# Attention plus sparse feed-forward: four column groups for the values product, GpSimd sums for the denominators, adding DMAs for the keys' remainders

## The chip, the cores and the metric

One Trainium2 chip, a program on all 8 cores (two dies of four). Two cores share a batch; each has every second query. The metric is the device time of the slowest core in microseconds (us). There is no communication between cores.

## The reference

```python
x = x + tanh(g_xattn) * attention(layernorm(x), ctx, ctx)     # x (4,512,512), ctx (4,1601,512), 16 heads of 32
x = x + tanh(g_ffn) * ffn(layernorm(x))
# attention: softmax(q k^T / sqrt(32)) v, causal from the right: key k is seen by query q if k <= q + 1601 - 512
# ffn: h = silu(x w_gate) * (x w_up); of every 4 neighbours of h the 2 largest stay; h w_down      (512 -> 2048 -> 512)
```

## The kernel before

A core has 256 queries and 1601 keys. Heads are worked in eight **pairs** (`u`), and the keys in 13 tiles of 128 (`kt`), the last of 65. Tiles go two at a time: a pair has seven **steps** (`STEPS`), the last with one tile. The causal mask cuts columns from tile 9 on: tiles 9 to 12 have 225, 161, 97 and 33 of the 256 query columns.

TensorE's order is written out by hand. For each step it computes the two tiles' scores for both heads (`score`, L919), adds the mask (`hide`, L929), computes two or three chunks of the scores once more with the queries on the partitions (`score_max`, L894), from which VectorE reads row maxima for a later pair, and multiplies the tiles of the step before with the values (`values`, L941). ScalarE takes exp of each tile from PSUM into a ring of six tiles (`probs`, L601). A step 3 also transposes the finished output of the pair before (`turn_o`, L955), after which VectorE divides, scales and adds it to `x_sb` (`add_attention`, L700 to L707). A step 5 ends with `max_row` (L903), which waits for VectorE's joined maxima (`join_max`, L691).

Scores use a rounded part (hi) and a remainder (lo) stacked on 97 partitions: `k_stack` holds k_hi, k_hi, k_lo and a row of ones, `q_stack` holds q_hi, q_lo, q_hi and the negated maximum. For pairs 0 to 3 ScalarE rounds straight into `k_stack` (`round_first`, L553) and GpSimd subtracts to make lo (`split_first`, L338). For the key groups 2 and 3 (pairs 4 to 7) ScalarE rounds `kT_raw` into `kT_hi` (`round_k`, L533) at pair 1, tiles 10 and 12, and pair 3, tiles 5 and 7; GpSimd makes `kT_lo` (`rest_k`, L445); then SyncE copies 12 slices with DMAs into `k_stack` (`fill_stack`, L386), six for the first pair of the group and six for the second. TensorE waits for the first six (`wait_stack`) before the first chunk of pair 4, which stands in step 6 of pair 2, and before the first chunk of pair 6, in step 6 of pair 4.

Weights of the feed-forward: four early pieces are rounded by ScalarE in pairs 4 to 7 (L576) and split by GpSimd (L438). Later pieces are written negated by ScalarE (L579), and a GpSimd DMA that adds (L474) makes the remainder.

At the start the chunks of pair 0 alternate with one matmul of zeros each (`keep_warm`, L962), and wait for `k3_lo_ready` and `q_lo_ready`.

```python
for hh in range(2):
    last = pe.matmul(ps_o[u % 2][64 * hh:64 * hh + VW, q0:SQ], v_ones[0:K, g % 2, kt, 2 * (u % 2) + hh, 0:VW],
                     probs[0:K, e % P_RING, hh, q0:SQ], start=kt == 0, stop=kt == KT - 1, skip_group_check=True)
```

`VW` is 33: the 33rd column of `v_ones` is one, so the denominators come out with the values.

Of the kernel before, what the change touches and what calls it, by code (L numbers as in the profile page):

```python
# [26 lines left out]
P = 128  # L27
# [10 lines left out]
FIRST_PAIRS = 4  # L38
W_SLOTS = 8
EARLY_SLOTS = 4  # L40
ADDED_LO = (6, 7, 8, 9, 10, 11)


def build(nc, SK, x, k3, kT, v, consts, g_xattn, g_ffn, w_gate, w_up, w_down, out):
# [51 lines left out]
    TURN_O_STEP, ADD_STEP, STATS_STEP, ROW_STEP = 3, 3, 4, JOIN_STEP  # L96
    COPY_O_TILE, ROW_TILE = 1, STEPS[ROW_STEP][-1]
# [29 lines left out]
    with ExitStack() as es, ExitStack() as attention, ExitStack() as ffn:  # L127
# [42 lines left out]
        xn3 = att_sb("xn3", [P, QT, HG, 3, HD])  # L170
# [4 lines left out]
        oT = att_sb("oT", [64 + VW, SQ])  # L175
# [62 lines left out]
        k3_lo_ready = sem("k3_lo_ready")  # L238
# [8 lines left out]
        k_lo_ready = sem("k_lo_ready")  # L247
# [13 lines left out]
        pv_done = sem("pv_done")  # L261
        o_copied = sem("o_copied")
# [89 lines left out]
        EARLY_PERIOD = PAIRS - EARLY_SLOTS  # L352
        EARLY = {(EARLY_PERIOD + q, kt): (q, n) for q in range(EARLY_SLOTS) for n, kt in enumerate((3, 5, 7, 9))}

# [76 lines left out]
        def _(pool):  # L431
            def split_lo(q):
                hi, lo = w_slot(q)
                for n in range(4):
                    s = slice(W_PART * n, W_PART * n + W_PART)

                    pool.wait_ge(w_hi_ready, 4 * q + n + 1)
                    pool.tensor_tensor(lo[:, s], w_raw(q)[:, s], hi[:, s].bitcast(F32), ALU.subtract  # L438
                                       ).then_inc(w_lo_pool, 1)

            def rest_k(g, half):
                a, b = HALVES[half]

                pool.wait_ge(k_hi_ready, 2 * later(g) + half + 1)
                pool.tensor_tensor(kT_lo[:, a:b], kT_raw[:, later(g), a:b], kT_hi[:, a:b].bitcast(F32), ALU.subtract  # L445
                                  ).then_inc(k_lo_ready, 1)

            def split_pair(r):
                for i, part in enumerate(FIRST_PARTS):
                    if part[0] == r:  # L450
                        split_first(pool, i)
# [5 lines left out]
            split_pair(0)  # L457
            pool.wait_ge(k3_lo_ready, parts_until(0, 1, SK))
# [698 lines left out]
```

## Time and profile before

| | us |
|---|---|
| median of 3 runs | 219.08 (218.58 to 221.59) |
| the profiled execution, its time | 218.26 |
| its span, slowest core (core 3) | 216.2 |
| spans of the 8 cores | 212.6 to 216.2 |
| TensorE busy in the span | 199.0 (92%) |
| VectorE, ScalarE, GpSimd busy | 134.8, 127.7, 70.4 |

The time of the execution is 2.1 us more than its span. In the profile PE is TensorE's matmuls, PEld its weight loads, DVE VectorE, ACT ScalarE, POOL GpSimd and SP SyncE; L941 is line 941 of the kernel before. Matmuls are pipelined, so a busy PE is not one at its peak.

### The profile page before, as it was taken

The numbers are of one execution on the slowest core, as the hardware profiler recorded it, in microseconds if no ns is written. First come the engines' busy times: TensorE is split into PE (matmuls) and PEld (weight loads), VectorE is DVE, ScalarE is ACT, GpSimd is POOL, SyncE is SP. The second block draws the span as 40 slices with busy tenths as digits, with TensorE's granted clock in tenths as the row PEclk, the third lists the DMA queues.
The fourth block names the chain that finished last, engine by engine and source line by source line (L and its number), as shares of the span: only waits on it lengthen the run. The fifth ranks groups of instructions, "written<-read, shape, count | busy, mean of one in ns | idle before, by whom it ended". The sixth has DMA issues, their size and how long they took to land.

```text
span 216.2 us, 3755 instructions; the slowest of 8 cores (212.6 to 216.2 us)
## 1 busy us (share of the span) xinstructions
PE 199.0 (92%) x1389; PEld 143.5 (66%) x1389; DVE 134.8 (62%) x342; ACT 127.7 (59%) x252; POOL 70.4 (33%) x58
## 2 busy tenths in 40 slices
PE   5369789999999999999999999999998969999995
PEld 2044355665666656666666655499997959998884
DVE  2758996378675776757666221927397395586723
ACT  2067378686844856658766695129983986953100
POOL 9189959095600050622606344000110110110000
PEclk9967999999999999999999999999999996999999
DMA  5879969599999629940000000996889999398002
GB/s 144 214 211 341 241 175 203 140 280 286 365 271 234 206 46 206 214 164 0 0 3 0 0 3 0 270 303 244 326 164 276 267 221 215 70 199 177 2 0 97
DMA packets 8042, 36.63 MB, mean 169 GB/s; under 512 B 1484, under 2 KB 2892, under 8 KB 5720
## 3 DMA queue, kind: packets, MB, share of 16 engines
q1 hardware_dynamic: 6584, 29.58, 47.3%
q0 software_dynamic: 864, 6.29, 15.0%
q10 hardware_dynamic: 576, 0.53, 1.0%
q8 instruction: 11, 0.18, 0.3%
q14 instruction: 7, 0.06, 0.1%
HBM read 29.74 MB, written 0.52 MB: 140 GB/s over the span
## 4 chain that ended last, share of the span: by engine, by line
PE 69%; DVE 15%; ACT 9%; DMA 4%; issue 1%; SPq 0%
PE ps_o L941 20%; PE ps_max L894 13%; PE ps_s L919 11%; PE ps_o L1064 9%; PE ps_max L1047 5%; DMA k_raw<-k 4%; PE ps_s L1047 4%; ACT w_late_hi L576 3%; DVE xn L505 2%; DVE max_part L682 1%; PE ps_o L962 1%; ACT k_stack L553 1%; DVE kept L804 1%; PE ps_m L903 1%; ACT w_early_hi L576 1%
## 5 line engine op out<-in xcount | busy, mean ns | idle before, releaser
L601 ACT ACTIVATE probs<-ps_s 128x512 f32<-128x512 f32 (+4 forms) x98 | 48.2, 530 | 28.1 <-PE ps_s L929 13.8
L682 DVE TENSOR_REDUCE max_part<-ps_max 128x1 f32<-128x512 f32 (+1 forms) x80 | 49.3, 646 | 20.6 <-PE ps_max L894 20.0
L941 PE MATMUL ps_o<-probs,v_ones 128*33 128x256 f32 (+4 forms) x416 | 48.9, 353 | 0.0
L894 PE MATMUL ps_max<-k_stack,q_stack 96*128 96x512 f32 (+2 forms) x112 | 45.6, 440 | 1.2 <-DVE q_stack L663 0.9
L338 POOL TENSOR_TENSOR k_stack<-k_raw,k_stack 32x512 fp32r<-32x512 f32 (+4 forms) x25 | 31.5, 1284 | 13.8 <-ACT k_stack L553 13.6
L919 PE MATMUL ps_s<-q_stack,k_stack 97*128 97x256 f32 (+1 forms) x196 | 33.0, 286 | 0.1
L941 PEld LDWEIGHTS ps_o<-probs,v_ones 128*33 128x33 f32 (+1 forms) x416 | 19.5, 110 | 19.1 <-issue 4.4
L438 POOL TENSOR_TENSOR w_early_lo<-w_early_raw,w_early_hi 128x512 fp32r<-128x512 f32 x16 | 20.4, 1277 | 33.7 <-ACT w_early_hi L576 33.7
L894 PEld LDWEIGHTS ps_max<-k_stack,q_stack 96*128 96x128 f32 x112 | 20.9, 198 | 15.0 <-issue 4.9
L919 PEld LDWEIGHTS ps_s<-q_stack,k_stack 97*128 97x128 f32 (+1 forms) x196 | 27.7, 185 | 3.5 <-ACT probs L601 1.5
L553 ACT ACTIVATE k_stack<-k_raw 96x512 fp32r<-96x512 f32 (+4 forms) x25 | 15.3, 626 | 8.5 <-DMA k_raw<-k 8.5
L576 ACT ACTIVATE w_early_hi<-w_early_raw 128x512 fp32r<-128x512 f32 x32 | 20.2, 631 | 0.0
L679 DVE CUSTOM_DVE_ANT_0 hidden_out<-ps_max,consts_sb 128x322 f32<-128x322 f32 (+1 forms) x32 | 14.5, 454 | 8.0 <-PE ps_max L894 7.8
L962 PE MATMUL ps_o<-warm 128*128 128x512 bf16 x33 | 13.1, 487 | 2.3 <-DVE ps_o L655 2.3
L445 POOL TENSOR_TENSOR kT_lo<-kT_raw,kT_hi 128x1024 fp32r<-128x1024 f32 (+1 forms) x4 | 7.0, 1763 | 19.8 <-ACT kT_hi L533 19.8
L1047 PE MATMUL ps_max<-xT_hi,w_late_hi 128*128 128x256 f32 x32 | 9.7, 304 | 3.0 <-DVE silu L816 3.0
L474 POOL DMA_DIRECT2D w_early_lo<-w_down x4 | 3.5, 863 | 27.0 <-ACT w_early_lo L579 27.0
L1064 PE MATMUL ps_o<-w_early_lo,kept_hi 128*128 128x512 f32 (+1 forms) x32 | 12.0, 376 | 0.0
L1064 PE MATMUL ps_o<-w_early_hi,kept_hi 128*128 128x512 f32 (+1 forms) x32 | 12.0, 376 | 0.0
L1064 PE MATMUL ps_o<-w_early_hi,kept_lo 128*128 128x512 f32 (+1 forms) x32 | 12.0, 376 | 0.0
L816 DVE SCALAR_TENSOR_TENSOR silu<-silu,ps_max 128x512 f32<-128x512 f32 x8 | 5.5, 686 | 8.5 <-ACT silu L634 8.5
L647 ACT ACTIVATE mag<-hid 128x512 f32<-128x512 f32 x8 | 5.0, 627 | 8.9 <-DVE hid L826 8.9
(129 smaller groups left out, 371.3 us busy)
## 6 DMA issues: line engine op xcount, KB each, us to landing
k_raw<-k SPq DMA_DIRECT2D x8, 600.8 KB, 9.2
w_early_raw<-w_down SPq DMA_DIRECT2D x4, 1024.0 KB, 7.9
w_early_lo<-w_down POOLq DMA_DIRECT2D x4, 1024.0 KB, 9.7
v_ones<-v SPq DMA_DIRECT2D x4, 858.0 KB, 12.0
k_stack<-kT_hi SPq DMA_DIRECT2D x16, 200.2 KB, 4.4
w_early_raw<-w_gate SPq DMA_DIRECT2D x2, 1024.0 KB, 15.1
w_early_raw<-w_up SPq DMA_DIRECT2D x2, 1024.0 KB, 17.8
w_late_raw<-w_gate SPq DMA_DIRECT2D x2, 1024.0 KB, 10.1
```

Source lines behind the costliest of these rows:

```text
L338: eng.tensor_tensor(lo, k3_raw[2 * HD:3 * HD, r % 2, hh, a:b], lo.bitcast(F32), ALU.subtract).then_inc(k3_lo_ready, 1)
L438: pool.tensor_tensor(lo[:, s], w_raw(q)[:, s], hi[:, s].bitcast(F32), ALU.subtract).then_inc(w_lo_pool, 1)
L553: act.activation(k_stack[0:3 * HD, 2 * r + hh, a:b], k3_raw[:, r % 2, hh, a:b], ACT.Copy).then_inc(k3_hi_ready, 1)
L576: act.activation(hi[:, s], w_raw(q)[:, s], ACT.Copy).then_inc(w_hi_ready, 1)
L601: act.activation(probs[0:K, e % P_RING, :, q0:SQ], score_bank(u, kt)[0:K, :].rearrange("p (h q) -> p h q", h=2)[:, :, q0:SQ], ACT.Exp, sca ...
L682: dve.tensor_reduce(part, bank[:, 0:w], AX.X, ALU.max).then_inc(max_read, 1)
L894: pe.matmul(bank[:, 0:w], q_stack[0:3 * HD, 2 * u + hh, P * t:P * t + P], k_stack[0:3 * HD, slot(2 * u + hh), a:a + w], start=True, stop=T ...
L919: last = pe.matmul(bank[0:K, SQ * hh:SQ * hh + SQ], k_stack[:, slot(h), P * kt:P * kt + K], q_stack[:, h, :], start=hh == 0, stop=hh == 1 ...
L941: last = pe.matmul(ps_o[u % 2][64 * hh:64 * hh + VW, q0:SQ], v_ones[0:K, g % 2, kt, 2 * (u % 2) + hh, 0:VW], probs[0:K, e % P_RING, hh, q0 ...
L962: pe.matmul(bank[:, :], warm[:, 0:P], warm[:, :], start=True, stop=True)
L1047: last = pe.matmul(bank[n % 2][:, SQ * mm:SQ * mm + SQ], w[:, c, 2 * d + mm, :], xx[:, c, :], start=mm == 0 and c == 0 and k == 0, stop=mm ...
L1064: last = pe.matmul(bank[:, 0:b - a], x[:, j, m, P * t:P * t + P], w[:, m, a:b], start=j == first and m == 0 and k == 0, stop=j == JB - 1 a ...
```

## The change

1. **Values.** Both tiles of a step and both heads go to four groups of 32 output partitions (tile i and head hh to `64 * i + 32 * hh`), with 32 weight columns each, the two tiles interleaved in one `values(u, step)`.
2. **Denominators.** GpSimd adds the two tiles of probabilities of steps 0 to 5 into `sums` or the unused `xn` (`add_probs`); TensorE multiplies these with ones in three groups per pair (`denominators`), after steps 4 and 6 and in `finish_values`, and the last tile by itself. Exp of a tile now also waits until the ring slot's old tile was summed. The output has 128 partitions and 512 columns: `copy_o` copies all, `turn_o` makes four transposes, and VectorE sums the two partial denominators, inverts, multiplies by the gate and adds eight pieces of 32 columns to `x_sb`.
3. **Remainders by adding DMAs.** For pairs 0 to 3 ScalarE writes k_hi, k_hi, -k_hi (a column of signs as scale) and a GpSimd DMA adds the raw keys (`add_first`). For groups 2 and 3 ScalarE writes `kT_lo` as the negated copy in a second pass and one adding DMA of the whole group follows (`add_k`), after GpSimd's sums of pair 1 step 5 and of pair 3 step 4. Weight pieces 0 and 1 get the same (`add_w`); pieces 2 and 3 are still split by GpSimd, between its sums. ScalarE's early roundings start in pair 2.
4. **Start.** Maxima of pair 0 use only hi times hi (32 rows instead of 96) and do not wait for remainders; scores of pair 0 wait for them.

```diff
+HI_ONLY = 1
+SUMS = 6
-ADDED_LO = (6, 7, 8, 9, 10, 11)
+ADDED_LO = (0, 1, 6, 7, 8, 9, 10, 11)
+POOL_LO, VECTOR_LO = (2, 3), (4, 5)
+    DEN_AT = {4: 0, 6: 1}
-        EARLY = {(EARLY_PERIOD + q, kt): (q, n) for q in range(EARLY_SLOTS) for n, kt in enumerate((3, 5, 7, 9))}
+        EARLY_AT = [(2, 2), (2, 6), (2, 10), (3, 10)] + [(u, kt) for u in range(4, PAIRS) for kt in (3, 7, 10)]
+        POOL_AT = {(1, 5): ("k", 2), (3, 4): ("k", 3), (3, 5): ("w", 0), (5, 2): ("w", 1)}
+        POOL_AT.update({at: ("part", (POOL_LO[i // 4], i % 4)) for i, at in enumerate(
+            [(5, 4), (5, 5), (6, 2), (6, 4), (6, 5), (7, 2), (7, 4), (7, 5)])})
             def fill_stack(g):
                 sp.wait_ge(k_hi_ready, 2 * later(g) + 2)
-                sp.wait_ge(k_lo_ready, 2 * later(g) + 2)
+                sp.wait_ge(k_lo_added[later(g)], 16)
+            def add_first(h):
+                r, hh = h // 2, h % 2
+                pool.wait_ge(k3_hi_ready, parts_until(r, hh, SK))
+                pool.dma_start(k_stack[2 * HD:3 * HD, h, :], k3[r, 2 * HD:3 * HD, hh, :], accum_op=ALU.add
+                               ).then_inc(k3_lo_added[h], 16)
+            def add_k(g):
+                pool.wait_ge(k_neg_ready, 2 * later(g) + 2)
+                pool.dma_start(kT_lo[:, :], kT_v[g], accum_op=ALU.add).then_inc(k_lo_added[later(g)], 16)
+            def add_probs(u, step):
+                first, second = STEPS[step]
+                a, b, to = q_start(first), q_start(second), sum_slot(u, step)
+                pool.wait_ge(exp_done, KT * u + second + 1)
+                if group >= 2:
+                    pool.wait_ge(sums_used, group - 1)
+                if b > a:
+                    pool.tensor_copy(to[:, :, a:b], one[:, :, a:b])
+                pool.tensor_tensor(to[:, :, b:], one[:, :, b:], two[:, :, b:], ALU.add).then_inc(probs_summed, 1)
+                for step in range(SUMS):
+                    add_probs(u, step)
+                    if u + 2 < FIRST and step in (2, 4):
+                        add_first(2 * u + 4 + step // 4)
+                    if (u, step) in POOL_AT:
+                        ...
+                act.activation(kT_lo[:, a:b], kT_raw[:, later(g), a:b], ACT.Copy, scale=-1.0).then_inc(k_neg_ready, 1)
+                        if step < SUMS:
+                            act.wait_ge(probs_summed, SUMS * freed + step + 1)
+                for part in range(2):
+                    for t in range(QT):
+                        for hh in range(2):
+                            last = dve.scalar_tensor_tensor(xs, o[:, t, part, hh, :], weight[:, t, hh:hh + 1], xs,
+                                                            ALU.mult, ALU.add)
+                if u < HI_ONLY and n in (0, 1, 2, NCH - 1):
+                    pe.wait_ge(k3_hi_ready, parts_until(u, hh, a + w))
+                elif HI_ONLY <= u < FIRST and n == 0:
+                    pe.wait_ge(k3_lo_added[2 * u + hh], 16)
+                rows = HD if u < HI_ONLY else 3 * HD
+            def values(u, step):
+                for i, kt in enumerate(tiles):
+                    for hh in range(2):
+                        at, K, q0 = 64 * i + HD * hh, key_rows(kt), q_start(kt)
+                        last = pe.matmul(ps_o[u % 2][at:at + HD, q0:SQ], v_ones[0:K, g % 2, kt, 2 * (u % 2) + hh, 0:HD],
+                                         probs[0:K, (KT * u + kt) % P_RING, hh, q0:SQ], ...)
+            def denominators(u, group):
+                pe.wait_ge(probs_summed, SUMS * u + 2 * group + 2)
+                for i in range(2):
+                    for hh in range(2):
+                        last = pe.matmul(ps_o[u % 2][at:at + HD, SQ + q0:], ones_v[:, :],
+                                         sum_slot(u, 2 * group + i)[:, hh, q0:], ...)
```

## Rows read from the trace of the kernel before

**Rows 1.** Page, part 2: busy tenths in 40 equal slices of the span.

```profile
PE   5369789999999999999999999999998969999995
PEclk9967999999999999999999999999999996999999
```

**Rows 2.** Table by stage, one pair each; the first line names the columns.

```profile
core 3: us, PE busy (x) PEld busy (x) DVE busy (x) ACT busy (x) POOL busy (x), PEclk, DMA share, GB/s
25.29:40.95 15.66, 14.14 (x105) 8.78 (x104) 11.38 (x24) 10.86 (x24) 10.40 (x10) 1.00 0.79 183
...
56.10:69.72 13.62, 13.62 (x105) 8.54 (x105) 8.97 (x26) 7.12 (x15) 2.09 (x2) 1.00 1.01 292
...
123.30:133.89 10.59, 10.54 (x89) 6.44 (x89) 1.54 (x5) 8.27 (x18) 5.09 (x4) 1.00 0.01 2
```

**Rows 3.** Timeline, TensorE, from 85.30: first to 85.36, then to 85.60 (start, us, what).

```profile
85.33 0.41 PE L941 MATMUL ps_o<-probs,v_ones 128*33 128x256 f32 x2
...
85.33 0.63 PE L941 MATMUL ps_o<-probs,v_ones 128*33 128x256 f32 x4
```

**Rows 4.** Groups by line and form: xcount, busy us, mean ns, idle before.

```profile
L941 PE MATMUL ps_o<-probs,v_ones 128*33 128x256 f32 x288 | 38.9, 386 | 0.0
...
L1047 PE MATMUL ps_s<-xT_hi,w_early_hi 128*128 128x256 f32 x32 | 8.9, 283 | 0.0
```

**Rows 5.** Timeline, TensorE, pair 4: a values step between two chunks.

```profile
85.12 0.28 PE L894 MATMUL ps_max<-k_stack,q_stack 96*128 96x256 f32 x1
85.33 1.06 PE L941 MATMUL ps_o<-probs,v_ones 128*33 128x256 f32 x8
86.32 0.50 PE L894 MATMUL ps_max<-k_stack,q_stack 96*128 96x512 f32 x1
```

**Rows 6.** Timeline, VectorE, pair 2 (start, us, what, idle before and its releaser).

```profile
62.54 0.18 DVE L700 RECIPROCAL den_inv<-ps_m 128x4 f32<-128x4 f32 x1 [0.37 <-PE ps_m L955]
...
66.03 0.42 DVE L679 CUSTOM_DVE_ANT_0 hidden_out<-ps_max,consts_sb 128x256 f32<-128x256 f32 x1 [0.74 <-PE ps_max L894]
```

**Rows 7.** Lines L438 and L707: duration ns min/median/max.

```profile
L438 POOL TENSOR_TENSOR w_early_lo<-w_early_raw,w_early_hi x16: 1267/1278/1286, 86.8 to 131.7; 128x512 fp32r<-128x512 f32 x16
...
L707 DVE SCALAR_TENSOR_TENSOR x_sb<-att,tanhs,x_sb x8: 351/352/1264, 48.9 to 135.3; 128x128 f32<-128x128 f32 x8
```

**Rows 8.** Timeline: how keys of group 2 reach TensorE (ACT, SP and its landing, PE).

```profile
55.34 0.68 ACT L533 ACTIVATE kT_hi<-kT_raw 128x578 fp32r<-128x578 f32 x1
...
58.27 1.18 SPq L386 DMA_DIRECT2D k_stack<-kT_hi  x2
...
62.36 1.03 SPq L386 DMA_DIRECT2D k_stack<-kT_lo  x1
DMA to landing us min/median/max: 5.3/5.5/5.7
...
68.10 0.71 PE L894 MATMUL ps_max<-k_stack,q_stack 96*128 96x512 f32 x2
```

**Rows 9.** The same for group 3 (SP, its landing, PE).

```profile
78.87 1.13 SPq L386 DMA_DIRECT2D k_stack<-kT_hi  x2
...
82.64 0.97 SPq L386 DMA_DIRECT2D k_stack<-kT_lo  x1
DMA to landing us min/median/max: 4.3/4.3/4.3
...
95.35 0.71 PE L894 MATMUL ps_max<-k_stack,q_stack 96*128 96x512 f32 x2
```

**Rows 10.** Line L474, adding DMAs of 1024 KB issued at 186.2 and 191.3.

```profile
DMA to landing us min/median/max: 8.8/9.4/9.9
```

**Rows 11.** Timeline of the start (PE, DVE).

```profile
13.41 0.79 PE L894 MATMUL ps_max<-k_stack,q_stack 96*128 96x512 f32 x1 [0.86 <-DVE q_stack L663]
24.74 3.10 DVE L505 TENSOR_SCALAR xn<-x_sb,mv,root 128x384 f32<-128x384 f32 x2
27.89 0.66 PE L863 MATMUL ps_o<-consts_sb,xn 128*128 128x128 f32 x4 [1.44 <-DVE xn L505]
```

More of the change, by code:

```diff
@@ L169, in build @@
         kT_lo = att_sb("kT_lo", [P, SKP], F32R)
-        xn3 = att_sb("xn3", [P, QT, HG, 3, HD])
+        with ExitStack() as start:
+            xn3 = start.enter_context(nc.sbuf_tensor("xn3", [P, QT, HG, 3, HD], F32))
+        sums = att_sb("sums", [P, 2, 2 * SQ])
         qT_hi = att_sb("qT_hi", [P, G - 1, SQ], F32R)
@@ L246, in build @@
         k_hi_ready = sem("k_hi_ready")
-        k_lo_ready = sem("k_lo_ready")
+        k_neg_ready = sem("k_neg_ready")
+        k_lo_added = [sem(f"k_lo_added{i}") for i in range(2)]
         q_turned = sem("q_turned")
@@ L316, in later, with sum_slot @@
             return g - FIRST // 2
+        GROUPS = SUMS // 2
+        def sum_slot(u, step):
+            ring = (xn, sums)[(GROUPS * u + step // 2) % 2]
+            return ring[:, step % 2, :].rearrange("p (h q) -> p h q", h=2)
         def wait_stack(eng, g, r):
@@ L431, in _, with split_lo @@
         def _(pool):
-            def split_lo(q):
+            def split_lo(q, n):
                 hi, lo = w_slot(q)
[L434 to L451, printed above, removed]
+                s = slice(W_PART * n, W_PART * n + W_PART)
+                pool.wait_ge(w_hi_ready, 4 * q + n + 1)
+                pool.tensor_tensor(lo[:, s], w_raw(q)[:, s], hi[:, s].bitcast(F32), ALU.subtract
+                                   ).then_inc(w_lo_pool, 1)
+            def add_first(h):
[3 more added lines that the diff above has]
+                               ).then_inc(k3_lo_added[h], 16)
@@ new lines, in add_probs @@
+            def add_probs(u, step):
+                first, second = STEPS[step]
+                a, b, to = q_start(first), q_start(second), sum_slot(u, step)
+                one, two = (probs[:, (KT * u + kt) % P_RING, :, :] for kt in STEPS[step])
+                group = GROUPS * u + step // 2
+                pool.wait_ge(exp_done, KT * u + second + 1)
[4 more added lines that the diff above has]
+                pool.tensor_tensor(to[:, :, b:], one[:, :, b:], two[:, :, b:], ALU.add).then_inc(probs_summed, 1)
@@ L893, in score_max @@
                     pe.wait_ge(max_read, c - M_BANKS + 1)
-                pe.matmul(bank[:, 0:w], q_stack[0:3 * HD, 2 * u + hh, P * t:P * t + P],
-                          k_stack[0:3 * HD, slot(2 * u + hh), a:a + w], start=True, stop=True).then_inc(max_scored, 1)
+                rows = HD if u < HI_ONLY else 3 * HD
+                pe.matmul(bank[:, 0:w], q_stack[0:rows, 2 * u + hh, P * t:P * t + P],
+                          k_stack[0:rows, slot(2 * u + hh), a:a + w], start=True, stop=True).then_inc(max_scored, 1)
             def max_row(u):
@@ L930, in hide @@
                           ).then_inc(s_ready, 1)
-            def values(u, kt):
-                e, K, q0, g = KT * u + kt, key_rows(kt), q_start(kt), u // 2
-                pe.wait_ge(exp_done, e + 1)
-                if kt == 0:
+            def values(u, step):
+                g, tiles = u // 2, STEPS[step]
+                pe.wait_ge(exp_done, KT * u + tiles[-1] + 1)
+                if step == 0:
                     pe.wait_ge(v_loaded[g % 2], 16 * (g // 2 + 1))
@@ L953, in turn_o @@
                     pe.wait_ge(x_added, u)
-                for t in range(QT):
-                    last = pe.transpose(ps_m[:, P * t:P * t + 64 + VW], oT[:, P * t:P * t + P],
-                                        ident[0:64 + VW, 0:64 + VW])
+                for i in range(2):
+                    for t in range(QT):
+                        at = QT * P * i + P * t
+                        last = pe.transpose(ps_m[:, at:at + P], oT[:, at:at + P], ident)
                 last.then_inc(o_turned, 1)
@@ L1003, in _ @@
                     if step >= 1:
-                        for kt in STEPS[step - 1]:
-                            values(u, kt)
+                        values(u, step - 1)
+                        if step in DEN_AT:
+                            denominators(u, DEN_AT[step])
                     elif u >= 1:
-                        for kt in STEPS[-1]:
-                            values(u - 1, kt)
+                        finish_values(u - 1)
                     for pair, i in chunks[-1:]:
```

141 lines of the change are left out of this document (86 added, 55 removed).

## The prediction

> **What bounds the kernel now.** I read the busy slices first. TensorE's row shows nines from about 38 us to the end of attention near 134 [rows 1]. The table by stage says it in numbers, one pair a line: pair 2 takes 13.62 us with TensorE busy all of it, ScalarE 7.12, VectorE 8.97 and GpSimd 2.09; pair 0 takes 15.66 with ScalarE at 10.86; pair 7 takes 10.59 with ScalarE at 8.27 [rows 2]. Pairs 3 to 5 are like pair 2. So in attention a microsecond taken from TensorE is a microsecond won, until a wait of its own in-order queue takes its place. The feed-forward, from 140 us on, isn't touched. The third view is the path of the keys of groups 2 and 3 to TensorE [rows 8, 9], as the change moves every part of it.
>
> **Values product.** An fp32 matmul shows as two records. One of 256 columns lasts 386 ns, while a single-pass one of 256 lasts 283 [rows 4]. The 0.103 between them is the streaming of 256 columns once more (256 at 2.4 GHz are 0.107), so an fp32 pass streams two cycles a column, about 0.214 us. Eight of them end in 1.06 us [rows 5] and not in 8 x 0.214 = 1.7: two start together at 85.33, and with the next two the group lasts 0.22 longer [rows 3]. Two column groups do run at once. If four do, a step of two tiles needs 0.43 instead of 0.86. Per pair the columns were 9 x 256 + 225 + 161 + 97 + 33 = 2820; they become 5 x 256 + 161 + 33 = 1474 for the values and 3 x 256 + 33 = 801 for the denominators. 545 columns less at 1.67 ns (0.43/256) are 0.91 us per pair. Against it the turned output: two transposes of 97 columns become four of 128. The four of 128 at 27.89 end in 0.66 [rows 11], a lone one's 0.3 and three times 0.11, two cycles a column again. So 0.17 of streaming becomes 0.43. Net 0.65 us per pair, **-4.6 us** in pairs 0 to 6. The number of switches between full-width and narrow matmuls stays, as denominators stand next to values. That four groups run at once isn't in the trace; if they don't, rival D holds.
>
> **What gives that back in the pairs.** VectorE's part after the turn was a reciprocal (0.18 [rows 6]), a product and an add (0.352 [rows 7]), some 0.85; now it is a reduce, a reciprocal, a multiply and eight adds of 32 columns, eleven operations at 0.18, the reciprocal's price, 2.0 or 1.2 us more. Before, it stood idle 0.74 us before the last chunk of step 4 [rows 6]; TensorE now comes to `max_row` 1.5 us sooner, so the slack is about used up. GpSimd now runs sums of 1.28 us each [rows 7], six a pair, some 7.3 us. The add of L707 lasted 351 ns seven times and 1264 once, in pair 1, when GpSimd was subtracting [rows 7]: VectorE can be held up for one GpSimd instruction. The new multiply that makes `weight` reads and writes SBUF, like L505, which took 1.55 us for 384 columns at 24.74 while GpSimd worked [rows 11]. ScalarE gets about 1.6 us of negating copies in pairs 1 and 3 (two halves, the shorter 0.68 [rows 8]) and double roundings in pairs 2 to 5, where two of them in one step (2.1 us) outlast TensorE's step (about 1.8). Together I take **+2.5 us**, bounds 0 and +5.5.
>
> The Trainium skill, SBUF — State Buffer, section Summary: rules for kernel authors, says that when VectorE has two SBUF inputs (or a two-port mode) and GpSimd reads SBUF, the later one waits until the other is done. By that rule the 1264 would be the rule's case; the new adds have one input in PSUM and would escape it, and only `weight` would not, at up to 1.28 us a pair, which would be 7.7 over six pairs.
>
> **Keys of groups 2 and 3.** This is the largest term. Before: the second half of k_hi ends at 56.02, SyncE issues from 58.27, once GpSimd has lo, the sixth copy is issued at 62.36 and lands up to 5.7 later, at 68.06; TensorE's chunk that waits for it starts at 68.10 [rows 8]. There is no slack. It comes at +12.0 in the pair, as pair 4's at 95.35 does [rows 9], so it isn't late either. After: ScalarE adds 0.98 + 0.58 for the negated halves (to about 57.6); GpSimd, done with its sums of pair 1 by then, issues one DMA of 801 KB. The nearest rows are the adding DMAs of 1024 KB: 8.8 and 9.9 us from issue to landing [rows 10]. Scaled by size that is 6.9 to 7.7; the DMA engines are full at that time (share 1.01 [rows 2]), so I take 8, bounds 6.9 and 9.9. Lo is there at 65.7 instead of 58.27, +7.4. The copies then run without the weights beside them: group 3's six took 82.64 + 4.3 - 78.87 = 8.1 us [rows 9], group 2's 9.8, so 1.7 come back. TensorE stands at step 6 of pair 2 for **+5.7 us** (4 to 9), and everything behind it in its queue with it. Group 3: before, its six are there at 86.94, and the chunk is at 95.35 [rows 9], 8.4 of slack. After, the DMA is issued behind the sum of step 4 (tile 9 is exponentiated at about +10 in the pair, the sum ends at +12), so lo is there at about +20 instead of +9.2, 10.8 later: **+2 us** (0 to 5). Standing 5.7 us also costs clock: after the idle stretch of the start the third and fourth slice (10.8 to 21.6 us) show a clock of 0.6 and 0.7, half speed for some 7 of 10.8 us, though TensorE was at work again [rows 1]. Half speed over 4 us costs 2. **+2 us** (0 to 3). Head 7's adding DMA is issued at about +12.5 in pair 1 and wanted some 4.5 us later; 200 KB copies took up to 5.7 [rows 8]: **+0.5** (0 to 3).
>
> **Start.** TensorE's first chunk, at 13.41, waited for q's remainder, the last 0.86 of it idle [rows 11]; without it, 0.5 us sooner. But 14 chunks now use 32 rows of the array between matmuls on 128. The only change of shape that the trace prices is L894 to L941 and back: 0.10 and 0.10 us beyond the streaming, plus a weight load that isn't hidden (0.03 and 0.11) [rows 5], 0.35 a round. 14 rounds are 4.9, of which VectorE's 0.6 per chunk hides some once the clock is up: +2.0, bounds -0.5 (no price) and +4.9. The two normalizing operations no longer meet GpSimd's subtractions: the wait of 1.44 before L863 goes [rows 11]. Together **+0.6** (-1.9 to +4.9).
>
> The Trainium skill, TensorEngine Tiling (Array Packing), section Tiling Modes, says that changing the tiling mode, not merely the tile, drains the engine. Our rows show it for columns; with it the start costs the +2.0, without it -0.5.
>
> **Pair 7 and the end.** GpSimd has six sums and two parts of a weight before its last sum: 4 x 1.28 + 1.4 + 0.9 + 2 x 1.28 = 10.0 us, from the exp of tile 1 at +1.4. The last denominators come at +11.4, and end at +12.0 against 10.59: **+1.4** (-1.5 if GpSimd turns out quicker, to +2.5). After it, on the path: the copy of 512 columns instead of 256 (+0.2), the turns (+0.26), VectorE's +1.2: **+1.7** (0.9 to 2.5).
>
> **Sum.** -4.6 + 2.5 + 5.7 + 2 + 2 + 0.5 + 0.6 + 1.4 + 1.7 = +11.8. On the profiled execution's 218.26 that is **230 us**; its time is 0.8 below the median of the runs shown, 219.08.
>
> **Rivals.**
> - **A, the forecast (0.60):** TensorE waits for the keys of pair 4; 230 us, its own range 222 to 238.
> - **B, the adding DMA is in time (0.20):** if its landing took under about 2 us, or the copies went much faster, the terms 5.7 + 2 + 2 fall: 218.26 + 2.1 = 220 us. For it: the copies of group 3 ran quicker. Against it: no adding DMA in the trace landed under 8.8.
> - **C, faster (0.14):** TensorE's columns are all that counts. The mechanism is the four groups with nothing to give back: -4.6, start -1.9, pair 7 -1.5, the end +0.9, = -7.1, 211 us. It decides if group 2's lo lands before TensorE's step 6 less 8 us, and GpSimd's sums take under 1 us. For it: TensorE is busy all through pairs 2 to 6. Against it: the zero slack.
> - **D, four groups aren't at once (0.06):** if four streams share two places, a values step stays 0.86 and the denominators come on top at 0.86 each: 2.3 + 1.3 = 3.6 us a pair more than A, eight pairs 29 us, less the stalls that this hides: about 250 us. The trace shows two groups, never four.
>
> **How the numbers follow.** What a measurement here can tell is about 2%, 4.4 us: faster is under 214.7, slower over 223.5. A ends slower except for its lowest corner, B within, C faster, D slower: slower 0.66, same 0.20, faster 0.14. The range takes A and B with their bounds, 216 to 238, and leaves out C and D, 0.20.
>
> **What would show it.** Right, if TensorE has a gap of 4 to 9 us in step 6 of pair 2 that ends with a landing in `k_stack`, and a smaller one in pair 4; if a values step of 256 columns shrinks from 0.99 to about 0.56; if the pairs without gap take 13.0 to 13.6; if the clock falls in or behind the gap; if pair 7 ends on a sum of GpSimd. Wrong, if `kT_lo` lands within 3 us of its issue, if starts of four matmuls don't stand together, or if the first 14 chunks keep their pace.

## The result, and the profile after

The changed kernel takes 260.69 us (median of 4 runs, 259.69 to 261.63), the kernel before, run beside it, 218.83 us: the ratio is 1.193, 95% interval 1.186 to 1.199. The forecast was 230 us with a range to 238. The direction held; the size did not, by 31 us. Some executions of a kernel were in a slower state, among them the profiled ones of e7, e10 and e11, so the table of experiments gives the median of the others, its "kept" column, beside that of all.

The page of the profiled execution, core 6 of 8 (spans of the cores 243.0 to 259.7 us), busy tenths as in [rows 1]:

```profile
span 259.7 us, 4380 instructions; the slowest of 8 cores (243.0 to 259.7 us)
PE   6499899976992999982997999968899998899995
PEclk9855579999996557997696558997999999799999
```

TensorE's row still has most of its nines; the two slices with a 2 hold the two waits of the forecast. What differs most from [rows 1] is the row below: 5, 5, 5, 7 in the start, and again 6557, 7, 6, 655 in the middle of attention, where the kernel before has nines throughout. The table by stage, one pair a line, columns as in [rows 2]:

```profile
core 6: us, PE busy (x) PEld busy (x) DVE busy (x) ACT busy (x) POOL busy (x), PEclk, DMA share, GB/s
32.90:47.60 14.70, 14.06 (x122) 9.20 (x120) 8.93 (x22) 11.48 (x24) 8.44 (x10) 0.92 0.66 148
47.60:65.70 18.10, 14.16 (x138) 8.64 (x137) 11.22 (x35) 14.25 (x27) 9.39 (x12) 1.00 1.00 293
65.70:86.80 21.10, 15.19 (x134) 8.84 (x134) 10.35 (x34) 10.53 (x21) 7.83 (x9) 0.83 0.86 200
86.80:105.70 18.90, 18.87 (x135) 11.51 (x135) 10.46 (x33) 11.41 (x21) 8.33 (x10) 0.64 0.25 67
105.70:125.90 20.20, 14.85 (x134) 8.73 (x134) 10.94 (x33) 10.34 (x21) 7.81 (x9) 0.87 1.00 215
125.90:144.40 18.50, 16.82 (x135) 10.37 (x135) 11.94 (x33) 9.30 (x19) 10.59 (x11) 0.78 0.46 105
144.40:162.60 18.20, 18.15 (x131) 11.03 (x130) 9.25 (x31) 8.98 (x18) 9.06 (x9) 0.62 0.00 1
162.60:176.50 13.90, 11.38 (x138) 7.09 (x135) 2.72 (x13) 8.47 (x19) 12.65 (x14) 0.96 0.26 96
sum 143.60, PE 123.49 PEld 75.41 DVE 75.80 ACT 84.76 POOL 74.10; mean PE 15.44 PEld 9.43 DVE 9.48 ACT 10.60 POOL 9.26
```

The same table of the kernel before, core 3, up to the last turn (pairs 4 and 6, and the sum; pairs 0, 2 and 7 stand in [rows 2]):

```profile
83.20:96.80 13.60, 13.60 (x104) 8.52 (x104) 8.93 (x26) 9.19 (x19) 5.12 (x4) 1.00 0.82 199
110.40:123.20 12.80, 12.80 (x101) 7.98 (x100) 8.03 (x24) 9.19 (x19) 5.11 (x4) 1.00 0.00 1
sum 109.20, PE 106.87 PEld 66.72 DVE 68.14 ACT 74.75 POOL 45.97; mean PE 13.36 PEld 8.34 DVE 8.52 ACT 9.34 POOL 5.75
```

Two kinds of pair have grown. Pairs 1, 2, 4, 5 and 7 hold idle time of TensorE (18.10 against 14.16 busy in pair 1), and 2, 4 and 5 some half clock too. Pairs 3 and 6 have none, 18.87 busy of 18.90, and are 5 us too long because the granted clock is 0.64 and 0.62, i.e. the 1.2 GHz level over some 70% of them. That this is the clock and not more work is seen on core 5 of the same execution, whose pairs 3 and 6 ran at 2.4 GHz, and whose pair 2 ran mostly at 1.2:

```profile
62.70:81.50 18.80, 18.80 (x135) 11.41 (x135) 10.29 (x33) 10.56 (x21) 7.65 (x9) 0.65 0.87 197
81.50:95.10 13.60, 13.54 (x135) 8.12 (x135) 10.27 (x34) 11.24 (x21) 8.45 (x10) 1.00 0.48 117
132.20:145.50 13.30, 12.29 (x132) 7.47 (x131) 9.56 (x32) 8.89 (x18) 10.18 (x11) 1.00 0.00 0
```

So pair 3 costs 18.90 - 13.60 = 5.3 us for the clock alone, pair 6 4.9 (5.9 by its busy time, 18.15 - 12.29, as core 5 also waited 1.0 us in it). And at full clock a pair of the changed kernel is as long as before: 13.60 and 13.60, the last-but-one 13.30 and 12.80.

The account of the slowest cores, 216.2 to 259.7 us, +43.5: scores begin at 32.9 instead of 25.3, **+7.6**. TensorE idle between there and the last turn, 143.60 - 123.49 = 20.1 against 109.20 - 106.87 = 2.3, **+17.8**. TensorE busy 123.49 against 106.87, **+16.6**, and this is half clock, as the experiments show. The clock costs even a little more: e10, below, is busy for 106.07 us on a core with only some 4 us at half clock, worth 2, so the work itself is some 3 us less than before, and the clock takes some 19.5 us here (an estimate from these figures). Behind the last turn, 83.2 against 81.7, **+1.5**. What TensorE waited for on core 6 (line, releaser: us in total, times, longest), from 32.9 to 176.6:

```profile
PE ps_max L954 <- DMA k_stack<-kT_lo: 9.3, 2, 5.1
PE ps_max L954 <- DMA k_stack<-k: 2.7, 2, 2.3
PE ps_max L954 <- DVE max_part L732: 2.5, 2, 1.7
PE ps_o L1021 <- POOL sums L485: 1.5, 1, 1.5
PE ps_max L954 <- DVE max_part L729: 1.1, 1, 1.1
PE ps_m L1048 <- ACT oT L614: 0.8, 1, 0.8
```

The first line is the two waits of the forecast (pairs 2 and 4; the adding DMAs of 801 KB, line L466, landed 10.1 and 8.8 us after issue). The second is the adding DMAs of the two heads of pair 3 (line L460, issued at 55.4 and 61.1, landed 8.5 and 8.3 us later); the third VectorE, behind `weight`.

The values product does what it says. Timeline of core 5, pair 3 (start, us, what), first up to 84.12 as in [rows 3], then whole steps as in [rows 5]:

```profile
84.07 0.42 PE L1008 MATMUL ps_o<-probs,v_ones 128*32 128x256 f32 x4
...
84.07 0.64 PE L1008 MATMUL ps_o<-probs,v_ones 128*32 128x256 f32 x8
87.31 0.60 PE L1048 MATMUL ps_m<-consts_sb,oT 128*128 128x128 f32 x4
87.84 0.64 PE L1008 MATMUL ps_o<-probs,v_ones 128*32 128x256 f32 x8
```

Four records start together where two did. The eight records of a step (four fp32 matmuls, two records each) end in 0.64 instead of 1.06, and the next chunk starts 0.57 behind the step's start instead of 0.99: four column groups run at once.

### The profile page after: what moved, and what is told of

It is laid out like the page before. It is cut to its first block, busy times and chain, and to the rows that moved or that the text cites. A ratio compares the mean times of both kernels' runs of the same rounds, so it can differ in the third digit from the quotient of the medians.

```text
span 259.7 us, 4380 instructions; the slowest of 8 cores (243.0 to 259.7 us)
## 1 busy us (share of the span) xinstructions
PE 226.3 (87%) x1627; PEld 154.3 (59%) x1629; DVE 145.2 (56%) x409; ACT 138.8 (53%) x264; POOL 88.7 (34%) x97
## 4 chain that ended last, share of the span: by engine, by line
PE 53%; DMA 15%; DVE 12%; ACT 11%; issue 4%; SPq 3%; ACTq 0%; POOL 0%; POOLq 0%
PE ps_max L954 12%; PE ps_o L1156 8%; PE ps_s L984 7%; DMA kT_lo<-kT 7%; PE ps_o L1008 7%; DMA k_stack<-kT_lo 4%; DMA consts_sb<-consts 4%; PE ps_max L1139 4%; PE ps_o L1054 4%; PE ps_o L1021 3%; PE ps_s L1139 3%; SPq L402 3%; ACT w_late_hi L621 2%; ACT probs L649 2%; DVE x_sb L760 2%
## 5 line engine op out<-in xcount | busy, mean ns | idle before, releaser
L954 PE MATMUL ps_max<-k_stack,q_stack 96*128 96x512 f32 (+5 forms) x112 | 54.3, 514 | 15.5 <-DMA k_stack<-kT_lo 9.3
L954 PEld LDWEIGHTS ps_max<-k_stack,q_stack 96*128 96x128 f32 (+1 forms) x112 | 24.8, 236 | 43.4 <-DVE max_part L732 14.4
L984 PE MATMUL ps_s<-q_stack,k_stack 97*128 97x256 f32 (+1 forms) x196 | 40.4, 327 | 1.4 <-ACT probs L649 1.1
L485 POOL TENSOR_TENSOR xn<-probs 128x512 f32<-128x512 f32 (+2 forms) x24 | 27.9, 1164 | 31.1 <-ACT probs L649 16.3
L485 POOL TENSOR_TENSOR sums<-probs 128x512 f32<-128x512 f32 (+2 forms) x24 | 27.4, 1142 | 28.8 <-ACT probs L649 28.7
L1008 PE MATMUL ps_o<-probs,v_ones 128*32 128x256 f32 (+4 forms) x416 | 35.3, 400 | 0.3 <-ACT probs L649 0.2
L597 ACT ACTIVATE k_stack<-k_raw,signs 96x512 fp32r<-96x512 f32 (+4 forms) x25 | 17.6, 720 | 6.0 <-DMA k_raw<-k 5.9
L621 ACT ACTIVATE w_early_hi<-w_early_raw 128x512 fp32r<-128x512 f32 x32 | 20.1, 628 | 0.0
L1054 PE MATMUL ps_o<-warm 128*128 128x512 bf16 x32 | 16.4, 617 | 2.4 <-DVE ones_v L704 2.4
L1008 PEld LDWEIGHTS ps_o<-probs,v_ones 128*32 128x32 f32 (+1 forms) x416 | 9.4, 115 | 14.6 <-issue 6.8
L624 ACT ACTIVATE w_early_lo<-w_early_raw 128x512 fp32r<-128x512 f32 x24 | 14.9, 623 | 0.0
L760 DVE SCALAR_TENSOR_TENSOR x_sb<-ps_m,weight,x_sb 128x32 f32<-128x32 f32 x64 | 11.6, 245 | 0.6
## 6 DMA issues: line engine op xcount, KB each, us to landing
k_raw<-k SPq DMA_DIRECT2D x8, 600.8 KB, 15.9
v_ones<-v SPq DMA_DIRECT2D x4, 858.0 KB, 13.7
```

The lines of the kernel that those rows point to most:

```text
L485: pool.tensor_tensor(to[:, :, b:], one[:, :, b:], two[:, :, b:], ALU.add).then_inc(probs_summed, 1)
L597: act.activation(k_stack[0:3 * HD, 2 * r + hh, a:b], k3_raw[:, r % 2, hh, a:b], ACT.Copy, scale=signs[:, 0:1]).then_inc(k3_hi_ready, 1)
L621: act.activation(hi[:, s], w_raw(q)[:, s], ACT.Copy).then_inc(w_hi_ready, 1)
L760: last = dve.scalar_tensor_tensor(xs, o[:, t, part, hh, :], weight[:, t, hh:hh + 1], xs, ALU.mult, ALU.add)
L954: pe.matmul(bank[:, 0:w], q_stack[0:rows, 2 * u + hh, P * t:P * t + P], k_stack[0:rows, slot(2 * u + hh), a:a + w], start=True, stop=True) ...
L984: last = pe.matmul(bank[0:K, SQ * hh:SQ * hh + SQ], k_stack[:, slot(h), P * kt:P * kt + K], q_stack[:, h, :], start=hh == 0, stop=hh == 1 ...
```

## The experiments

All times are medians. The span is the median of the eight cores in the profiled execution, which is less swayed by one core whose clock fell once more than the others'. The last column is the kernel before, run beside each. The text goes by the kept figures.

| kernel | what it is | us, all runs | us, kept (how many) | span | before, kept |
|---|---|---|---|---|---|
| before | | 218.8 | 218.6 (3) | 215.3 | |
| after | the change | 260.7 | 260.7 (4) | 252.1 | 218.6 |
| e3_hi_only | before + 32-row start | 226.0 | 225.5 (3) | 221.8 | 219.6 |
| e8_add_k | before + adding DMAs for groups 2, 3 | 229.3 | 229.3 (3) | 225.2 | 217.5 |
| e9_add_k_fill | e8 + zero matmuls in the waits | 233.1 | 231.9 (2) | 227.8 | 218.3 |
| e12_gap | before + one gap of 0.9 us | 219.7 | 219.7 (3) | 215.2 | 218.3 |
| e1_fill | after + zero matmuls in the stack waits | 256.5 | 255.8 (2) | 246.7 | 219.6 |
| e4_warm32 | after, warm matmuls on 32 rows | 253.6 | 252.2 (1) | 243.4 | 219.6 |
| e2_sub_k | after, GpSimd subtracts groups 2, 3 | 248.9 | 247.5 (1) | 240.1 | 219.6 |
| e10_start_undone | e2 + start as before | 241.6 | 241.6 (1) | 230.6 | 218.3 |
| e5_no_adding | e10 + no adding DMA for any key | 249.3 | 248.0 (2) | 241.2 | 217.5 |
| e6_no_weight | e5 without the multiply | 246.7 | 246.7 (3) | 241.6 | 217.5 |
| e7_no_sums | e5 without denominators | 228.2 | 228.5 (3) | 220.0 | 217.5 |
| e11_start_no_sums | e10 without denominators | 235.6 | 230.9 (1) | 228.4 | 218.3 |

**What a fall of the clock costs: e1, e8, e9, e12.** The first experiment filled the two stack waits of the changed kernel:

```
+                if u in (4, 6) and i == 0:
+                    pe.wait_ge(max_read, c - M_BANKS + 1)
+                    keep_warm(ps_max[c % M_BANKS], FILL)      # FILL = 26
                 wait_keys(u, i)
```

> The kernel after, with 26 zero matmuls of 512 columns (5.6 us at full clock) put ahead of the two waits of TensorE for the copied keys (first chunk of pair 4 and of pair 6), where it stood idle 5.1 and 4.2 us. Theory: the idle stretch is what drops the clock, and the 20 us at half clock behind it are the larger part of what the waits cost. Then the fill keeps the clock up through both waits and the time falls by 10 to 20 us, to 241 to 251, though the waits themselves stay. Rival: the clock falls because four narrow matmuls at once count for less, whatever stands before; then the half-clock stretches stay and the time is 258 to 263. Second rival: the half clock costs little; same 258 to 263 but with a clock near 1.

Ratio 1.165 (1.150 to 1.179) against 1.193: some 6 us better, but short of the 10 to 20 us. On core 4 the clock was 1.00 in pairs 1 to 4 and pair 3 took 13.60, so the four narrow matmuls at once do not hold it down by themselves; on other cores other waits brought it down instead (half clock in attention 7 us on core 4, 33 on core 0). So the same two waits were then tried on the kernel before, where nothing else waits. e8 takes over that one part of the change (`add_k`, ScalarE's negated copies):

```
-                    rest_k(g, half)
+                    add_k(g)            # once per group
...
+                act.activation(kT_lo[:, a:b], kT_raw[:, later(g), a:b], ACT.Copy, scale=-1.0).then_inc(k_neg_ready, 1)
```

> The kernel before with one part of the change alone: adding DMAs make the remainders of key groups 2 and 3, with ScalarE's negated copies for them; two column groups, no sums, start as before. If a wait costs only itself: stack waits of about 5 us in pair 2 and 0 to 3 in pair 4, 223 to 227 us. If TensorE's clock then stays at half over 10 to 20 us of work behind each, as in the changed kernel: 229 to 237 us. If the clock comes back within 3 to 7 us here, where the matmuls are wide, 226 to 229 us, and the narrow matmuls of the change are what kept it down.

Ratio 1.052 (1.041 to 1.064), 229.3 us: at the lower edge of the second case. Waits, then the table by stage for pairs 2 and 3, and last the stretch at half clock by itself, cut where the wait ends, core 1:

```profile
PE ps_max L894 <- DMA k_stack<-kT_lo: 4.8, 1, 4.8
```

```profile
54.40:74.90 20.50, 15.55 (x104) 9.29 (x104) 9.27 (x26) 8.25 (x18) 1.01 (x1) 0.87 0.88 203
74.90:92.20 17.30, 17.30 (x104) 10.63 (x104) 8.81 (x25) 10.17 (x19) 0.87 (x1) 0.76 0.47 112
...
69.70:72.33 2.63, 0.00 (x1) 0.01 (x1) 0.00 (x0) 0.00 (x0) 0.00 (x0) 0.50 1.00 234
72.33:83.40 11.07, 11.07 (x47) 6.74 (x49) 5.35 (x11) 4.19 (x8) 0.00 (x0) 0.50 0.63 164
```

The clock falls inside the wait of 4.8 us and stays at half for 13.7 us, 11.1 of them with TensorE busy without a break (on the eight cores 10.2 to 13.7, of which 8.0 to 11.1 busy), in a kernel without the four groups. The two pairs take 37.8 us instead of 27.3 [before 13.7 + 13.6]: 4.8 is the wait, the other 5.7 nearly all the clock, as 11.1 us at half speed cost 5.5. e9 keeps the lateness and takes only the idleness away (30 zero matmuls ahead of each wait).

> The kernel before with adding DMAs for key groups 2 and 3 (as e8_add_k, 229.3 us, half clock for 10.2 to 13.7 us behind a wait of 4.3 to 6.6), and 30 matmuls of zeros (512 columns, single pass, some 6.4 us at full clock) put into TensorE's queue ahead of the stack waits of pairs 2 and 4. The data are late as before; TensorE is only not idle. If the half-clock stretch is what costs the second half of the loss: no half clock from 25 to 180 us, pair 3 back at 13.6 us, 223 to 227 us. If something else than the clock makes pairs 2 and 3 long (DMA traffic, ScalarE's negated copies): 228 to 231 us, with pair 3 still at 16 to 17 us.

Core 1 again:

```profile
55.00:75.80 20.80, 20.67 (x135) 11.72 (x135) 8.93 (x26) 8.23 (x18) 1.01 (x1) 1.00 0.84 209
75.80:89.40 13.60, 13.60 (x104) 8.52 (x104) 8.95 (x26) 9.95 (x19) 0.87 (x1) 1.00 0.55 131
```

No half clock on any core in these pairs, pair 3 back at 13.60, the two pairs 34.4 us: 3.4 less than e8, though the filling was longer than the wait. DMA traffic and ScalarE's copies are as in e8, so pair 3's 17.30 was the clock. The total missed its forecast (ratio 1.063, 1.052 to 1.074) because of the filling itself: pair 4, where e8 waited 0.4 us at most, got the same 6.4 us of it and took 20.0.

> The kernel before with one short gap of TensorE put in: in step 2 of pair 4 it waits, behind the scores and before the row-maxima chunks, for the exponential of the tile just scored, 0.8 to 1.6 us of idle TensorE. If so short a wait costs only itself: 219.5 to 221 us, no half clock. If it drops the clock for 7 us or more of work: 222 to 226 us and a half-clock stretch at about 90 to 110 us.

```
+                    if (u, step) == GAP_AT:      # (4, 2)
+                        pe.wait_ge(exp_done, KT * u + tiles[-1] + 1)
```

Core 1, waits and pair 4:

```profile
PE ps_max L895 <- ACT probs L602: 0.9, 1, 0.9
```

```profile
81.30:96.10 14.80, 13.86 (x104) 8.57 (x104) 8.91 (x26) 9.20 (x19) 5.10 (x4) 1.00 0.77 187
```

Ratio 1.007 (1.003 to 1.011). A lone gap of 0.9 us costs 1.2 us and no clock. In the changed kernel the third fall on core 6 (half clock from 137.8 us) began at the end of a wait of 1.7 us, with a wait of 4.2 us ending 15 us earlier. The length of a wait alone does not decide it. In the changed kernel cores 5 and 6 both waited 2.3 us for the same adding DMA of a head (until 60.8 and 64.0): core 5 went to half for 13.7 us, core 6 stayed at full clock. On core 4 a wait of 1.3 us (until 53.7) was enough for 3.4 us at half clock, from 55.1.

**The start: e3, e4.** e3 puts the start of the change alone into the kernel before: the 32-row maxima of pair 0, and with them their waits (the chunks no longer wait for the remainders, the first score does):

```
...
+                rows = HD if u < 1 else 3 * HD
-                pe.matmul(bank[:, 0:w], q_stack[0:3 * HD, 2 * u + hh, P * t:P * t + P],
+                pe.matmul(bank[:, 0:w], q_stack[0:rows, 2 * u + hh, P * t:P * t + P],
```

> The kernel before with one part of the change alone: maxima of pair 0 from hi times hi (32 rows), no wait for the remainders. Theory: each chunk on 32 rows between zero matmuls on 128 costs a change of shape, and at half clock more; scores of pair 0 begin 3 to 8 us later than the 25.3 of before, time 222 to 227. Rival: the late start in the kernel after comes from its DMAs and from ScalarE, not from the 32 rows: then this is 217 to 219.

Scores begin at 31.3 to 32.6 us instead of 22.4 to 25.3, half clock lasts 20.5 to 23.9 us instead of 3.4 to 6.8, the pairs behind are as before (13.6). The start of e3, then of the kernel before, core 3 of each:

```profile
12.00:32.30 20.30, 19.96 (x43) 6.93 (x41) 11.60 (x26) 6.62 (x11) 13.67 (x10) 0.50 0.92 255
```

```profile
12.00:25.30 13.30, 11.43 (x46) 5.93 (x43) 10.05 (x24) 7.12 (x13) 13.15 (x10) 0.74 0.95 282
```

TensorE waits for hardly anything there (0.3 us in 20.3), so it is the chunks that take the time. Ratio 1.027 (1.018 to 1.037); the whole +7 us of the start is in this one edit. e4 gives the warming matmuls between the chunks 32 rows too, so that the shape doesn't change:

> The kernel after, but the zero matmuls between the chunks of pair 0 use 32 rows as the chunks do, so that the shape does not change between them. If the change of shape is what costs, the 14 rounds take 0.2 to 0.3 us less each and scores begin 3 to 5 us earlier than 33.5: 255 to 258. If what costs is that the clock stays at half on 32 rows, it stays at half here too, and the start gains at most the drains.

Timelines of one round, chunk and warming matmul, after (core 6), then e4 (core 6):

```profile
23.09 0.61 PE L1054 MATMUL ps_o<-warm 128*128 128x512 bf16 x1
23.63 0.79 PE L954 MATMUL ps_max<-k_stack,q_stack 32*128 32x512 f32 x1
```

```profile
18.81 0.65 PE L1054 MATMUL ps_o<-warm 32*128 32x512 bf16 x1
18.90 0.98 PE L954 MATMUL ps_max<-k_stack,q_stack 32*128 32x512 f32 x1
19.69 0.65 PE L1054 MATMUL ps_o<-warm 32*128 32x512 bf16 x1
```

A round takes 0.88 us, the changed kernel's 22.37 to 23.63 took 1.26, both at half clock: the change of shape costs 0.37, 14 rounds 5.2 us. Scores begin at 25.1 to 28.5, 5 us sooner than in the changed kernel, and the run is some 8.5 us faster, though the clock stays at half for 17.1 to 20.5 us all the same. So the start has two parts: the change of shape, the larger one, and a clock that doesn't rise over chunks of 32 rows, whichever shape stands between them.

**Which parts of the change make the waits: e2, e10, e5.** e2 lets GpSimd subtract the keys of groups 2 and 3, behind its sums, with `add_k` gone:

```
+                    pool.tensor_tensor(kT_lo[:, a:b], kT_raw[:, later(g), a:b], kT_hi[:, a:b].bitcast(F32), ALU.subtract
+                                       ).then_inc(k_neg_ready, 1)
```

> The kernel after, but the remainders of the key groups 2 and 3 are again made by two GpSimd subtractions each, at the same places in its order, and ScalarE's negating passes go. Theory: TensorE's waits for k_stack (5.1 and 4.2 us) and the half-clock stretches behind them go: 25 to 32 us less, 228 to 236. Rival: GpSimd's subtractions, behind its sums, are no earlier than the DMA, or other waits drop the clock as well: 245 to 260.

247.5 us, 13 below the changed kernel (the spans 12), where 25 to 32 were expected. On core 6 the stack waits shrink to 0.9 us; the waits for head adding DMAs (2.4) and VectorE (4.2 in two lines) stay, and on core 5 one of the former (2.0 us) is followed by 17.1 us at half clock. e10 undoes the start as well.

> e2_sub_k (248.9 us) with the start undone too: GpSimd subtracts the remainders of pairs 0 and 1, row maxima of pair 0 from 96 rows; adding DMAs are left for the heads of pairs 2 and 3 and the two weights alone. Scores begin at 22 to 25 us instead of 31 to 32. By the theory, that the start costs 7 us by its 32-row chunks: 239 to 243 us, the pairs as in e2_sub_k. If the 7 us are taken back by a later wait (ScalarE's roundings of heads 4 to 7, the adding DMA of head 7): 245 to 249 us with pair 0 or 1 longer by as much.

241.6 us, spans 9.5 lower: the start isn't taken back elsewhere. Its core 2 has 4 us at half clock in attention, so that its rows show what is left without the clock:

```profile
71.20:84.80 13.60, 13.11 (x135) 8.04 (x135) 10.26 (x34) 9.79 (x19) 9.36 (x8) 1.00 0.28 86
sum 122.00, PE 106.07 PEld 64.67 DVE 78.27 ACT 81.41 POOL 83.35; mean PE 13.26 PEld 8.08 DVE 9.78 ACT 10.18 POOL 10.42
```

```profile
PE ps_max L974 <- DVE max_part L752: 3.1, 3, 1.7
PE ps_max L974 <- DMA k_stack<-k: 3.0, 3, 1.2
PE ps_m L983 <- DVE neg_max L761: 1.8, 5, 0.4
```

TensorE is busy 106.07 us, about what it was before (106.87), and idle 15.9 instead of 2.3. In the +16.6 of the account above there is thus no added work: it is the clock. Pair 3 is busy 13.11 instead of 13.60, the 0.5 that the four groups save, and as long as before, as it now waits 0.4 us for `neg_max`.

e5 removes the last adding DMAs of keys (GpSimd subtracts the heads of pairs 2 and 3 too).

> The changed kernel with none of the keys' adding DMAs: GpSimd subtracts the remainders of all keys, as before, and pair 0's row maxima are taken from 96 rows again. Left of the change: the four column groups, the sums on GpSimd, the two gate/weight adding DMAs and the new end of a pair. If the adding DMAs and the 32-row start are what the change loses by (directly, and by the half-clock stretches behind their waits): scores begin near 25 us as before, no half-clock stretch over 7 us after that, 226 to 234 us. If the sums on GpSimd and the longer end of a pair are the larger part: 238 to 248 us, with the pairs 14.5 to 16 us long at full clock.

248.0 us, slower than e10, and neither case of the expectation gives the reason. Pair 1 of core 2, and the two largest waits of attention:

```profile
39.00:68.60 29.60, 20.04 (x140) 11.92 (x137) 11.89 (x35) 12.33 (x25) 21.77 (x24) 0.74 0.61 199
```

```profile
PE ps_o L1013 <- ACT probs L661: 4.6, 2, 4.4
PE ps_o L1026 <- POOL xn L499: 4.3, 1, 4.3
```

GpSimd needs 21.77 us for pair 1's sums and remainders, TensorE waits for its sums, ScalarE for the ring of probabilities that they free. So the adding DMAs of the heads were no free choice: at this place in its order GpSimd has no time for these remainders beside the sums.

**The sums and VectorE: e6, e7, e11.**

> As the run before it, but the small multiply that makes the weight (128x4, on VectorE, between the reciprocal and the additions to x) is left out, so the gate is not applied to the attention. If VectorE's small instructions are held up by GpSimd's sums mainly there (1.84 us once in the changed kernel's trace): 1 to 5 us below the run before it. If whichever VectorE instruction comes next is held up in its place: the same within 1 us.

```
-                dve.reciprocal(den_inv[:, :, :], den[:, :, :]).then_inc(tail_chain, 1)
...
-                dve.tensor_scalar(weight[:, :, :], den_inv[:, :, :], tanhs[:, 0:1], None, ALU.mult).then_inc(tail_chain, 1)
+                dve.reciprocal(weight[:, :, :], den[:, :, :]).then_inc(tail_chain, 2)
```

246.7 us (246.0 to 247.8) against 248.0 (246.7 and 249.3), and no difference in the spans: inconclusive as a time. As a mechanism it shows (core 2): e5's waits of 3.1 us for `max_part` are gone, but the stack wait is 2.6 instead of 1.6. What the multiply meets, in the changed kernel on core 6 (GpSimd, then VectorE):

```profile
134.00 1.57 POOL L485 TENSOR_TENSOR xn<-probs 128x512 f32<-128x512 f32 x1
```

```profile
133.78 1.83 DVE L754 TENSOR_SCALAR weight<-den_inv,tanhs 128x4 f32<-128x4 f32 x1
135.64 1.49 DVE L760 SCALAR_TENSOR_TENSOR x_sb<-ps_m,weight,x_sb 128x32 f32<-128x32 f32 x8
```

A multiply of four elements a partition, 0.23 us elsewhere, lasts until GpSimd's sum ends; TensorE waits 1.7 us for the maxima behind it.

> As the first run of this job, but the denominators are left out: no sums on GpSimd and no matmuls for them (the last tile's aside), and a constant is inverted in their place. What is left of the change is the four column groups and the longer end of a pair. If the sums give the gain back (GpSimd, its hold on VectorE, the ring of probabilities): pairs of 12.8 to 13.2 us and 213 to 219 us. If another engine (ScalarE's exponentials, VectorE's maxima) sets a pair anyway: pairs of 13.6 us and 219 to 223 us. If the four groups themselves lose (more mode changes, power): over 225 us.

```
-                    add_probs(u, step)
...
-                            denominators(u, DEN_AT[step])
```

228.5 us, ratio 1.047 (1.031 to 1.063), above the range of every case but the last. A pair at full clock, core 5:

```profile
72.30:85.10 12.80, 11.89 (x111) 7.59 (x111) 10.11 (x34) 9.70 (x19) 3.91 (x3) 1.00 0.20 71
```

It takes 12.8 us instead of 13.6, as forecast, with TensorE busy 11.89, so the last case, that the four groups themselves lose, has only its time right and not its reason. On core 5 (span 216.0, against 212.6 of that core before) half clock covers 10.2 us of attention, on core 3 (226.1) 27.3, in stretches that begin behind waits of 1.1 to 1.6 us for VectorE, ScalarE or the stack. With the sums gone VectorE's longer end of a pair is late by itself.

> e10_start_undone without the denominators: no sums on GpSimd, no matmuls for them but those of the last tile, a constant inverted in their place. By the trace of e7_no_sums pairs at full clock take 12.8 us without sums and 13.6 with them, and the last pair ends 3 us sooner: 8 x 0.8 + 3 = 9.4 us below e10_start_undone by the matmuls alone. If GpSimd's sums also hold VectorE up and so cause waits of TensorE that drop its clock (pairs 4 to 6): 14 to 22 us below it, at 219 to 227 us.

By the kept figures, one execution of each kernel, this is 10.7 us below e10, about the 9.4 of the matmuls alone; over all runs it is 6.0, in the spans 2.2. What the sums cost stays open between these, and the second case (14 to 22 us) is not borne out. The quicker TensorE runs into the keys earlier (it waits up to 5.0 us for the stack, core 7 in pair 2) and spends 24 to 37 us of attention at half clock, against 4 to 26 in e10, so at least part of the gain is paid back in waits and clock.

No version with the four groups comes down to the kernel before: the nearest, e7, leaves the denominators out and is 4.7% above it. Not tried: the changed kernel with every wait filled; four groups with the denominators made without GpSimd.

## Why the prediction was wrong, step by step

- **The clock, +2 (0 to 3): the step that failed.** It was sized as half speed over 4 us behind one wait, taken from the start of the kernel before [rows 1], whose own reading was some 7 us; no reason is given for the 4. One wait of 4.3 to 6.6 us brings 10.2 to 13.7 us at half clock, 8.0 to 11.1 of them with TensorE busy (e8), worth 3.4 us or more (e9 against e8), and each core of the changed kernel has two to five such falls in attention, up to 20.5 us each (core 6 from 137.8 to 158.3, busy throughout). On core 6 they make the +16.6, some 19.5 by the estimate above. Every wait was costed at its own length; nothing in the sum counted how many waits there are.
- **The start, +0.6 (-1.9 to +4.9): failed, +7.6.** The price of a change of shape was right: 0.35 a round in the forecast, 0.37 by e4. The Trainium skill, TensorEngine Tiling (Array Packing), section Tiling Modes, says that a change of tiling mode drains the engine; the 0.37 agrees with that. What was wrong is that VectorE's time per chunk would hide most of it "once the clock is up". The clock didn't come up: 20.5 to 23.9 us at half, by the 32-row chunks alone (e3).
- **Four groups, -4.6: right in kind, about right in size.** 0.64 for 1.06 a step; the step 0.57, 0.56 forecast; 0.5 us less work a pair at full clock, 0.65 forecast. Rival D is excluded.
- **The give-back, +2.5 (0 to 5.5): too small.** On core 6 TensorE waits 2.5 + 1.1 + 0.6 us for VectorE and 1.3 for ScalarE's exponentials, 5.5, the upper bound; in e10, core 2, 3.1 + 1.8 + 1.1 and 0.7, 6.7. By the rule of the Trainium skill that the prediction cites (SBUF — State Buffer, section Summary: rules for kernel authors) `weight` is the operation that GpSimd can hold. The trace agrees: on core 6 it lasted 229 ns three times and 341 to 1827 ns five times, while the adds with one input in PSUM, mean 245 ns, are the same without sums (e7, 244). Which of the two engines was the later to issue, the rows above do not show. Its price for six pairs, 7.7, was too high: all eight multiplies together lasted 2.9 us more than 229 ns each.
- **Keys of group 2, +5.7 (4 to 9): right where nothing went before it.** 5.1 to 5.9 on cores 0, 2 and 6 of the changed kernel, 4.3 to 6.6 in e8. On the other five cores the clock had already fallen behind an earlier wait, TensorE came later and waited 0 to 3.5: a loss taken in one term is missing in another, which the sum did not foresee. The landing taken as 8 was 10.1 and 8.8. **Group 3, +2 (0 to 5): 4.2** on core 6, in its bounds. Rival B, the DMA in time, is excluded by this.
- **The head's adding DMA, +0.5 (0 to 3): 2.7,** near its bound, but mostly not where it was put: head 7's cost 0.4 us, head 6's, which is not in the sum, 2.3. They landed 8.3 and 8.5 us after issue; the copies taken as the nearest rows took up to 5.7.
- **Pair 7 and the end, +1.4 and +1.7:** pair 7 13.9 against 11.3 up to the last turn and +1.5 behind it, 4.1 for 3.1. The last denominators come 11.8 us into the pair, forecast 11.4, behind a sum of GpSimd.
- Rival A was the right story with the wrong price. With the clock and the start taken out, 11.8 - 2 - 0.6 = 9.2 were forecast and 43.5 - 19.5 - 7.6 = 16.4 are left on the slowest core, so the waits were too small as well: most stayed within or just above their bounds, but nearly all at the upper side.

## What to carry to other kernels

Count the waits that a change puts on a busy TensorE, not only their length: each may be followed by up to 20 us of work at half clock, though not each is. Where an engine is busy without a gap, as TensorE before with 2.3 us idle in 109, a part that shortens its work and adds waits anywhere on its queue has to be costed with the clock at its worst. And count what the helper engine has to do already: with the sums on GpSimd, the keys' remainders went to DMAs that land 8 to 10 us later.

## What was not expected of the hardware

- TensorE busy 18.87 of 18.90 us at a granted clock of 0.64: the engine was busy again and the clock did not come back for up to 20.5 us. It was so with narrow matmuls (after) and without them (e8, 8.0 to 11.1 us busy at half).
- Fourteen chunks of 32 rows between warming matmuls hold the clock at 1.2 GHz for 20 us; on 96 rows it was 3.4 to 6.8.
- Eight cores with the same program differ by 16.7 us in span (243.0 to 259.7): core 5 had 27 us at half clock and 14.9 idle in attention, core 6 52 and 20.1. In pair 5 the same wait of 1.7 us for VectorE was followed by 20.5 us at half clock on core 6, by 3.4 on cores 0 and 4 and by none on core 1. Why it falls at one such wait and not at another stays open.
